# Window attention of a four-layer kernel rebuilt on float32r row halves

## The diff under test

`attention(..., windowed=True)` goes, and `window_attention`, built like `cross_attention`, stands in its place.

- Q and K are split in two float32r parts. Three products (hi·hi, hi·lo, lo·hi) of 16 rows, two rows for the slopes and two for the maximum make 52 rows. Two such stacks lie in partitions 0 to 63 and 64 to 127, and serve different key groups.
- Q and K are projected transposed (weights stationary, tokens moving), so the 96 stack transposes of a sequence go. SBUF-to-SBUF DMAs on SyncE's queue put the parts at their rows: 48 for q, 6 for k and 4 for the maxima of a sequence.
- A score bank pair (1024 columns) is filled, reduced and exponentiated by one instruction: 16 maxima and 16 exponentials of a sequence instead of 32 and 32.
- A mask is added by a product over 64 rows for each half.
- `norm` and `xn` run three rounds ahead (two before), on three slots of two banks (six of one before).

```diff
-    QK = 2 * KT if windowed else KT
-    q_tok = sb(tag + "q_tok", [P, BT, HEADS, P], BF16)
-    qT = [sb(tag + f"qT{i}", [P, HEADS, SEQ], BF16) for i in range(2)]
+    HI, LO, PRODS = slice(0, 2 * HD), slice(2 * HD, 3 * HD), 3 * HD
+    TOP = PRODS + 2
+    ALL = TOP + 2
+    PAIRS_G, UNITS, RING, LAG = GROUPS // 2, 16, 5, 2
+    q_hi, q_lo = (sb("w_q_" + n, [P, PAIRS_G, SEQ], F32R) for n in ("hi", "lo"))
+    qT = [sb(f"w_qT{i}", [P, 2, PAIRS_G, BLOCKS, P], F32R) for i in range(2)]
+    kT = [sb(f"w_kT{i}", [P, PAIRS_G, BLOCKS, P], F32R) for i in range(2)]
...
+    order = steps("gather", [0], 3) + merge(units(range(UNITS)) + steps("pv", [UNITS // 2 - 1], 0), maxima[:12]) \
+        + norm[:1] + steps("q", [0], 2) + maxima[12:13] + norm[1:2] + outs[:1] + maxima[13:14] + outs[1:] + norm[2:] \
+        + maxima[14:] + steps("kv", [0], 2) + steps("mtr", [0], 1) + steps("otr2", [0], 0) + steps("xn", [0], 3) \
+        + steps("fc", [0], 0) + steps("q", [1], 2)
...
+        @block.sync
+                if what == "mtr":
+                    def spread(part, top):
+                        for rt in range(2):
+                            row = 64 * rt + top
+                            sp.dma_start(qT[par][row:row + 1, :, :, :, :].bitcast(F32).rearrange("p a g b n -> p (a g b) n"),
+                                         part[:, rt * P:rt * P + P].bitcast(F32)).then_inc(max_spread, 16)
...
+                if what == "q":
+                    sp.wait_ge(q_lo_done, 2 * b + n + 1)
+                    cols = slice(2 * n, 2 * n + 2)
+                    for rt in range(2):
+                        for at, part in ((0, q_hi), (HD, q_hi), (2 * HD, q_lo)):
+                            at += 64 * rt
+                            for i in range(REP):
+                                row, h = 64 * rt + HD * i, i % 2 * KBLK
+                                sp.dma_start(qT[par][at:at + HD, i // 2, cols, :, h:h + KBLK].bitcast(F32).rearrange("p g b n -> p (g b) n"),
+                                             part[row:row + HD, cols, :].bitcast(F32).rearrange("p g (b n) -> p (g b) n", n=KBLK)
+                                             ).then_inc(q_spread[n], 16)
...
+                if what == "kv":
+                    sp.wait_ge(k_lo_done, b + 1)
+                    for rt in range(2):
+                        rows = slice(64 * rt, 64 * rt + 64)
+                        for at, part in ((0, k_hi), (HD, k_lo), (2 * HD, k_hi)):
+                            at += 64 * rt
+                            sp.dma_start(kT[par][at:at + HD, :, :, :].bitcast(F32).rearrange("p g b n -> p g (b n)"),
+                                         part[rows, :, :, :].bitcast(F32).rearrange("p b i n -> p (b i n)")).then_inc(k_spread, 16)
...
+        @block.tensor
+                if what == "q":
+                    for e in range(2):
+                        for k in range(QK):
+                            rhs = ctxT[:, k, :] if k < KT else xnT[par][:, k - KT, :]
+                            op = nc.tensor.matmul(banks("q", n)[:, 0, e * SEQ:e * SEQ + SEQ], wq[:, k, 2 * n + e, :],
+                                                  rhs, start=(k == 0), stop=(k == QK - 1))
...
+                if what == "p1":
+                    if n == 0:
+                        pe.wait_ge(q_spread[0], b * QLAND + QLAND)
+                        pe.wait_ge(k_spread, b * 96 + 96)
+                    if n == UNITS // 2:
+                        pe.wait_ge(q_spread[1], b * QLAND + QLAND)
+                    for e in range(2):
+                        first = max(0, qb + e - 1)
+                        for rt in range(2):
+                            rows = slice(64 * rt, 64 * rt + TOP)
+                            nc.tensor.matmul(banks("p1", n)[:, rt, e * COLS:e * COLS + COLS],
+                                             qT[par][rows, a, gi, qb + e, :], kT[par][rows, gi, first:first + 2, :],
+                                             start=(e == 0), stop=False, skip_group_check=True)
+                    for rt in range(2):
+                        rows = slice(64 * rt, 64 * rt + 64)
+                        op = nc.tensor.matmul(banks("p1", n)[:, rt, 0:2 * COLS], sel[rows, :], mask_q[rows, qb // 2, :],
+                                              start=False, stop=True, skip_group_check=True)
...
+                if what == "s":
+                    gi, kb, qn = unit_of(n)
+                    if n == 0:
+                        pe.wait_ge(max_spread, b * 64 + 64)
+                    for rt in range(2):
+                        rows = slice(64 * rt, 64 * rt + ALL)
+                        nc.tensor.matmul(banks("s", n)[:, rt, 0:REP * qn], kT[par][rows, gi, kb, :],
+                                         qT[par][rows, :, gi, kb:kb + qn // KBLK, :], start=True, stop=False)
+                    for rt in range(2):
+                        rows = slice(64 * rt, 64 * rt + 64)
+                        op = nc.tensor.matmul(banks("s", n)[:, rt, 0:REP * qn], sel[rows, :], mask_k[rows, :, 0:2 * qn],
+                                              start=False, stop=True)
...
-        layer(attention, work=work, windowed=True)
+        layer(window_attention, work=work)
```

More of the change, by code:

```diff
@@ L35 @@
 BLOCKS = SEQ // KBLK
[L39 to L45, removed]
 MASKED = -1e30
@@ L2205, in k_pairs @@
         return rows(w.reshape(-1, GROUPS // 2, 2, HD).transpose(0, 2, 3, 1).reshape(w.shape))
-    def parts(a):
-        out = []
-        for _ in range(PARTS):
-            out.append(a.astype(bf16))
-            a = (a - out[-1].astype(np.float32)).astype(np.float32)
-        return np.stack(out)
     pos = np.arange(SEQ)
-    key_pos = np.tile(pos.reshape(BLOCKS, 1, KBLK), (1, 2, 1)).reshape(BLOCKS, P)
     near = lambda d: (d >= 0) & (d < WINDOW)
     far = lambda d: np.where(near(d), 0.0, MASKED).astype(bf16)
-    mask_q = []
-    for t in range(BT):
-        blocks = [np.concatenate([key_pos[max(0, 2 * t + i - 1)], key_pos[max(0, 2 * t + i - 1) + 1]]) for i in range(2)]
-        keys = np.repeat(np.stack(blocks), KBLK, axis=0)
-        mask_q.append(far(np.tile(pos[t * P:t * P + P, None] - keys, (1, 2))))
-    kq = near(pos[None, :2 * KBLK] - key_pos[0][:, None])
-    slopes = np.power(np.float32(2.0), -8.0 * np.arange(HEADS, dtype=np.float32) / HEADS).astype(np.float32)
+    line = np.arange(KBLK)
+    sel = np.tile(np.eye(KBLK), (2, 2)).astype(bf16)
+    mask_q = np.zeros((KBLK, 2, 2, 2, 2, KBLK), bf16)
+    for qb in range(BLOCKS):
+        key = max(0, qb - 1) * KBLK + pos[:P].reshape(2, 1, KBLK)
+        mask_q[:, qb // 2, qb % 2] = far(qb * KBLK + line[:, None, None, None] - key)
+    mask_q = np.tile(mask_q.reshape(KBLK, 2, -1), (2, 1, 1))
+    mask_k = far(pos[None, :P] - line[:, None]).reshape(KBLK, 1, 2, 1, KBLK)
+    mask_k = np.tile(np.broadcast_to(mask_k, (KBLK, 2, 2, 2, KBLK)).reshape(KBLK, 2, 2 * P), (2, 1, 1))
+    slopes = np.power(np.float32(2.0), -8.0 * np.arange(HEADS, dtype=np.float32) / HEADS).astype(np.float32)
+    bits = 2.0 ** (11 - np.floor(np.log2(slopes)))
+    slope_hi = (np.round(slopes * bits) / bits).astype(np.float32)
+    rest = (slopes - slope_hi).astype(np.float32)
+    fine = 2.0 ** (11 - np.floor(np.log2(np.maximum(np.abs(rest), 2.0 ** -40))))
+    slope_lo = (np.round(rest * fine) / fine).astype(np.float32)
+    slope_rows = np.stack([slope_hi, slope_lo]).reshape(2, GROUPS // 2, 2, 2, 2).transpose(2, 0, 3, 1, 4)
     return {
@@ L2238, in layouts @@
         "m_wd": expert_rows(np.pad(L0_ffn_Wd, ((0, 0), (0, 0), (0, FT * P - FF)))),
-        "w_wq": rows(L1_xattn_Wq),
-        "w_wkv": rows(np.concatenate([L1_xattn_Wk, L1_xattn_Wv], 1)),
-        "w_wskv": rows(np.concatenate([L1_xattn_Wsk, L1_xattn_Wsv], 1)),
+        "w_wq": rows(L1_xattn_Wq).reshape(P, -1, GROUPS // 2, P),
+        "w_wk": np.stack([k_pairs(L1_xattn_Wsk), k_pairs(L1_xattn_Wk)]),
+        "w_wv": np.stack([rows(L1_xattn_Wsv), rows(L1_xattn_Wv)]),
         "w_wo": rows(out_heads(L1_xattn_Wo)),
@@ L2244, in layouts @@
         "f_b1": L1_ffn_b1, "f_ln_g": L1_ffn_ln_g, "f_ln_b": L1_ffn_ln_b, "f_b2": L1_ffn_b2,
-        "w_mask_q0": mask_q[0], "w_mask_q1": mask_q[1],
-        "w_mask_k": np.repeat(np.where(kq, 0.0, MASKED).astype(bf16)[:, None], REP, 1),
-        "w_slopes": parts(slopes), "w_kpos": np.ascontiguousarray((key_pos.T - SEQ // 2).astype(bf16)),
+        "w_sel": sel, "w_mask_q": mask_q, "w_mask_k": mask_k,
+        "w_slope_rows": np.repeat(slope_rows, BLOCKS * KBLK, 4).reshape(2, 2, 2, GROUPS // 2, 2, BLOCKS, KBLK).swapaxes(4, 5).reshape(16, -1),
+        "w_key_rows": np.tile((pos - SEQ // 2).astype(np.float32).reshape(1, BLOCKS, 1, KBLK), (GROUPS // 2, 1, 2, 1)).reshape(4, -1),
     }
```

883 lines of the change are left out of this document (355 added, 528 removed).

## The program it belongs to

```python
# 8 sequences, T = 256, HID = 512, 32 heads of 16, 8 key groups
q = heads(concat([ctx, layernorm(x)], -1) @ Wq)
k, v = heads(layernorm(x) @ Wk), heads(layernorm(x) @ Wv)
sk, sv = heads(ctx @ Wsk), heads(ctx @ Wsv)          # the second set of keys
scores = q @ concat([sk, k]).T / 4 + slope[head] * (key_pos - query_pos)
scores = where(0 <= query_pos - key_pos < 64, scores, -inf)
o = softmax(scores) @ concat([sv, v])
x = x + tanh(g) * (o @ Wo)
```

## The kernel as it stood

| what | value |
|---|---|
| median of 3 runs | 1843.51 us (1838.81 to 1843.67) |
| the profiled execution | 1842.36 us, span 1840.5 us |
| TensorE busy | 1530.1 us (83%) |
| VectorE, ScalarE, GpSimd busy | 956.7, 775.3, 270.3 us |
| first and last maximum of the window attention | 911.6 us, 1490.1 us |
| its first instruction | 864 us |
| score products of L698 between 1110 and 1410 us (128 for a sequence) | 496 |
| its six-product stack transposes in that stretch (L678 and L669) | 16.9 and 8.5 us |
| maxima of the cross attention, first and last | 35.5 us, 418.4 us |
| issue time of one 64-partition spread of the cross attention on SyncE | about 0.6 us |
| all DMA queue q1 | 36098 packets, 100.63 MB, 18.3% of 16 engines' span |

### One profiled run, no edit

The page is one execution under the profiler, slowest core; times in us unless marked ns, Lnnn a source line. Parts: engine busy times, 40 slices in busy tenths (PEclk is TensorE's granted clock), DMA queues, the critical chain, the costliest instruction groups (busy, mean ns, idle before and its releaser), DMA issues. The chain is left out here.

```text
span 1840.5 us, 26115 instructions
## 1 busy us (share of the span) xinstructions
PE 1530.1 (83%) x9765; PEld 906.3 (49%) x9862; DVE 956.7 (52%) x1636; ACT 775.3 (42%) x1013; POOL 270.3 (15%) x274
## 2 busy tenths in 40 slices
PE   3588888887818999995888999999999995688975
PEld 3454544543707888884443535445354442233332
DVE  2465655562263434442555446564555534787874
ACT  1045445545203434331324434353443442777783
POOL 0000002000022322211211202111121001221210
PEclk8699999999658999998989999999999997798887
DMA  6233233330423553432300001010010003000000
GB/s 182 77 80 79 65 73 61 77 68 25 164 89 112 184 203 141 171 109 81 129 12 25 25 13 38 6 31 14 24 36 1 2 2 144 0 12 23 12 23 23
DMA packets 43631, 121.34 MB, mean 66 GB/s; under 512 B 6881, under 2 KB 11793, under 8 KB 39697
## 3 DMA queue, kind: packets, MB, share of 16 engines
q1 hardware_dynamic: 36098, 100.63, 18.3%
q0 software_dynamic: 5760, 18.88, 3.3%
q10 hardware_dynamic: 1680, 0.49, 0.1%
HBM read 80.24 MB, written 23.07 MB: 56 GB/s over the span
## 5 line engine op out<-in xcount | busy, mean ns | idle before, releaser
L510 DVE TENSOR_REDUCE w_neg_max<-ps 128x2 f32<-128x512 f32 x256 | 173.4, 688 | 116.8 <-PE ps L702 77.3
L610 ACT ACTIVATE w_probs<-ps 128x512 f32<-128x512 f32 (+1 forms) x256 | 131.8, 544 | 149.8 <-PE ps L722 113.7
L990 DVE TENSOR_REDUCE c_neg_max<-ps 128x4 f32<-128x1024 f32 x128 | 155.4, 1223 | 48.4 <-PE ps L1124 47.8
L1062 ACT ACTIVATE c_probs<-ps 128x1024 f32<-128x1024 f32 x128 | 124.5, 1038 | 36.6 <-PE ps L1142 36.5
L698 PE MATMUL ps<-w_kT,w_qT 99*64 99x256 bf16 x1024 | 106.2, 288 | 8.7 <-DVE w_neg_max L510 4.6
L1124 PE MATMUL ps<-c_kT,c_qT 48*128 48x256 f32 x512 | 63.5, 337 | 53.6 <-DVE c_neg_max L990 38.0
L719 PE MATMUL ps<-w_qT,w_kT 102*128 102x512 bf16 (+1 forms) x256 | 90.8, 357 | 12.6 <-DVE w_neg_max L510 5.0
L1124 PEld LDWEIGHTS ps<-c_kT,c_qT 48*128 48x128 f32 x512 | 41.4, 200 | 103.7 <-DVE c_neg_max L990 51.5
L722 PE MATMUL ps<-w_mask_k,identb 128*128 128x512 bf16 (+1 forms) x239 | 83.3, 351 | 0.0
L698 PEld LDWEIGHTS ps<-w_kT,w_qT 99*64 99x64 bf16 x1024 | 38.5, 109 | 90.3 <-issue 74.2
L702 PE MATMUL ps<-w_mask_q,identb 128*128 128x512 bf16 x197 | 78.3, 398 | 0.0
(11 more groups left out here) (296 smaller groups left out, 3224.4 us busy)
## 6 DMA issues: line engine op xcount, KB each, us to landing
m_wgu<-in_m_wgu SPq DMA_DIRECT2D x8, 1408.0 KB, 5.8
y_d<-m_y SPq DMA_DIRECT2D x8, 1280.0 KB, 6.2
c_qT<-c_q_hi SPq DMA_DIRECT2D x64, 128.0 KB, 4.3
c_w_raw<-in_f_w SPq DMA_DIRECT2D x8, 1024.0 KB, 6.8
m_w_raw<-in_f_w SPq DMA_DIRECT2D x8, 1024.0 KB, 6.7
m_wd<-in_m_wd SPq DMA_DIRECT2D x8, 768.0 KB, 7.2
c_ctxT<-in_ctxT SPq DMA_DIRECT2D x8, 512.0 KB, 3.8
c_qT<-c_q_lo SPq DMA_DIRECT2D x32, 128.0 KB, 4.6
```

The lines of the kernel that those rows point to most:

```text
L510: nc.vector.tensor_reduce(neg_max[:, t, h:h + 2], bank(*j).rearrange("p (h k) -> p h k", h=2), AX.X, ALU.max, negate=True).then_inc(done[j ...
L610: nc.scalar.activation(weights(n), src, ACT.Exp).then_inc(done[jobs.slot(j)], 1)
L990: nc.vector.tensor_reduce(neg_max[:, t, :, 2 * ip:2 * ip + 2, gi], banks(*j).rearrange("p r (i k) -> p r i k", i=2), AX.X, ALU.max, negate ...
L1062: nc.scalar.activation(probs[:, n % RING, :, :], banks(*j), ACT.Exp).then_inc(done[jobs.slot(j)], 1)
```

## Expected

TensorE stays the bound: 424 us for eight sequences plus 80 for waits and start give 504 against 641 now; with 1 us a sequence for spreads, the gain is about 129 us, so 1715 us, range 1675 to 1775.

## Timing with the edit

New time over old: 0.9602, so faster.

The changed kernel takes 1767.62 us (median of four runs, 1763.7 to 1779.09) against 1843.59 us before: a ratio of 0.9602, with a 95% interval of 0.9554 to 0.965. It is 76 us faster, where the forecast was 129 us.

The account below looks back on a forecast made before the run.

Parts of the forecast that it names:

- TensorE sets the pace before the change: In the layer to be changed, TensorE is busy 98% at full clock, about 74 of 77 us a sequence; others at most 55%.
- Its work falls from 74 to 53 us a sequence: TensorE's work in the changed layer: 14 us saved on maxima and scores, 6.5 us on stack transposes; 424 us for eight.
- 0.62 and 0.5 forecast: TensorE's us per maximum unit (sixteen times) and score unit (fourteen times) in the changed layer, 10 plus 7 for 31.
- The layer now takes 641 us: Length of the layer before the change, against which the forecast set 504 us for the layer after it.
- 80 us of waits and start, from the cross attention, and 1 us a sequence for the spreads: Added to the layer's TensorE work: 80 us, as cross attention takes 430 for 350; 1 us a sequence for late spreads.
- Slower, if each small packet costs 150 ns: Query spreads' 6144 packets of 256 bytes fill DMA engines over 75 us a sequence; kernel near 1860 us; chance of slower 0.04.

## Afterwards

### Why the prediction was right in direction and too large in size

The main cause of the gain is that TensorE, which bounded the layer, has less to do for each sequence: in each round (the time from one sequence's addition to `x` to the next) it was busy 76.3 us before and is busy 58.5 us after. Its largest part tested alone is the masks added by two 64-row products side by side. With the masks of the changed kernel put back to full 128-row products and nothing else changed, the kernel took 1818.3 us instead of 1767.6 us, which gives up 50.7 of the 76 us. The transposes that turned the stacks of queries and keys, which took 25.4 us of TensorE in 300 us, are gone too; that part was not run alone, so what it is worth is argued from busy time and not shown.

Point by point:

- "TensorE sets the pace before the change": right. It was 98% busy at full clock in the 50 us that the forecast read, and 97% over five rounds. A round was 78.9 us, not the 77 us that came from counting products in a stretch of 300 us.
- "Its work falls from 74 to 53 us a sequence": the fall was nearly right, the level was not. TensorE was busy 76.3 us a round before and 58.5 us after, and 56.8 us in a round of 59.1 us when fewer DMAs and shorter reductions, as told below, had taken most of its waits away. So it fell by 18 to 20 us instead of 21, from a start 2 us higher, and 53 us was not reached in any run. A maximum unit took 0.38 us and a score unit 0.47 us, less than the 0.62 and 0.5 forecast, but only where the next unit followed at once; behind a wait and ahead of a product with the values a maximum unit took 0.66 us. By an estimate, 8 times the 3.8 us between 56.8 and 53, this term made the forecast about 30 us too short.
- "The layer now takes 641 us": wrong by 26 us. The end was put near the last maximum and the outputs behind it, at 1505 us; the last sequences end at 1531.5 us, so the layer took 667 us. This error by itself made the forecast gain too small, and it hides part of the miss in the number.
- "80 us of waits and start, from the cross attention, and 1 us a sequence for the spreads": this is the step that failed most. The layer was forecast at 512 us and took 591. In the full rounds TensorE idles 6.2 of 64.8 us and its clock is 0.98. Two causes were shown. SyncE issues the 24 spreads (the DMAs that put the parts of the queries at their rows) of the second query half one by one, 0.66 us each, so the ninth maximum began 19 us after the round's first scores, of which TensorE had waited 1.4 to 2.3 us for the last of them. And before that, TensorE waits for bank pairs that VectorE reduces in 1.22 us. The first hides most of the second. With the reductions halved, so that each maximum is taken over every second key, the round went from 64.8 to 64.4 us only: TensorE then idled 2.8 to 3.5 us at the ninth maximum, and its clock was at half behind it. With a quarter of the spreads from the third sequence on, which leaves scores that are not the reference's, it went to 61.9 us. With both it went to 59.1 us, and the kernel took 1719.4 us. That this lies near the 1715 us forecast confirms nothing: this kernel has less work than the forecast one. The layer then took 546 us, so these two account for about 45 of the 79 us missed. SyncE's queue was seen and summed, 35 us in a round of 58, but a sum below the round's length does not show whether one batch lands in time; priced at 1 us a sequence, it cost 2.9 us.
- The other 34 us: about 30 are TensorE's own work by the estimate above; no run separates them. The start, which was part of the 80 us, was not settled. The first exponential came 119.8 us after the layer's first instruction (108.0 us before the change), with TensorE busy 85.6 of the first 136 us at a clock of 0.74. Just before the first maximum TensorE idled 12.6 us for the key spreads, which SyncE issued from 914.4 us on, behind 24 query spreads begun at 899.5 us or before. With half of the first two sequences' spreads issued by ScalarE the kernel took 1764.5 us, no measurable gain, and ScalarE emptied the banks of k and v later; whether SyncE's issue sets the start stays open.
- "Slower, if each small packet costs 150 ns": this did not happen. An added packet cost about 33 ns of engine time; q1's mean over larger packets did not carry over to those of 256 bytes. It was the issue of the spreads that cost time: 24 in a row took 16 us, and the last landed 1.6 us later.

The gain forecast was 129 us, 53 too large: the layer after the change was put 79 us too short (about 45 for waits and some 30 for TensorE's work), and the layer before it 26 us too short, the other way. With the layer before the change put right, the forecast would have been about 1689 us, 79 us too low; that it came within 53 us is luck in part.

### What to carry to other kernels

When transfers replace engine work, count the issue time of each batch against its own deadline in the round (here 24 times 0.66 us, issued from 1.5 us after the round's first scores, against a maximum that came 19 us after them), not the queue's total against the round. When an edit that shortens one engine's work brings nothing, look for a second wait that ends at the same place before calling that engine irrelevant: halved reductions and fewer spreads shortened the round by 0.4 and 2.9 us alone, and by 5.7 us together. In this kernel, most of what row halves gave hung on the masks coming in halves too: full-row mask products in each unit took back two thirds of the gain.

### What the runs showed of the hardware

- A score unit of two 52-row products of 512 columns and two 64-row mask products took 0.47 us from start to start where the next unit followed at once; with 128-row masks it took 0.97 us, 0.5 us more, where one 128-row mask product of 512 columns took 0.23 us in the kernel before.
- With a wait of TensorE of 2.8 to 3.5 us once a round came stretches at 1.2 GHz (a 10 us stretch at a clock of 0.66, groups of four products of 0.80 us instead of 0.50); with the spreads cut to a quarter, the clock was 1.00 in the rounds.
- On SyncE's queue a spread of 32 KB in 256-byte packets was issued in 0.66 us, about as long as one of 128 KB in the cross attention (about 0.6 us); it landed 2.1 us after its issue (the median).
